# A graph layer's segment sums on one core: how TensorE and VectorE read the step table, and where the one-hot rows live

## The diff under test

The table of places becomes 32-bit words in place of 16-bit ones. TensorE reads it in two loads for each quad, each with the four words (16 bytes) of two steps, in place of one load with eight 16-bit words; both loads now stand ahead of the quad's wait and its four matmuls, where the one load stood between the second and third matmul of the quad before. The ring of one-hots grows from 12 to 24 (six quads); 16 of the 24 share memory with dT, the operand of the product stage, so VectorE waits for the last product before it fills the third quad. VectorE's two limits are packed, and those of two units (six quads) share one 32-bit word, so one load per six quads stands in place of four. The small one-row tables move into unused columns of w_all.

```diff
 UNITS = QUADS // 3
+LOAD = 2
+LOADS = -(-STEPS // LOAD)
...
-O_RING = 12
+O_RING = 24
+O_OWN = 8
...
+        one_hot = sb("one_hot", [P, O_OWN + 2 * K, P])
+        dT = one_hot[:, O_OWN:, :].rearrange("p (a k) n -> p a (k n)", a=2)
         outr = sb("outr", [P, 3, K, C])
-        one_hot = sb("one_hot", [P, O_RING, P])
 
...
+        need_up, need_down, clear_up, clear_down = (carve(UNITS, I32) for _ in range(4))
+        unit_two = carve(2 * (UNITS + 1), I32).rearrange("p (w u) -> p w u", w=2)
...
-        rels = sb("rels", [1, TILES // HT], I32)
-        starts = sb("starts", [1, 2], I32)
-
-        step_at = sb("step_at", [1, STEPS, 2], I16)
-        clear_up, clear_down = sb("clear_up", [1, UNITS], I32), sb("clear_down", [1, UNITS], I32)
-        done_at = sb("done_at", [1, 2, (BANKS + 1) // 3], I32)
-        need_up, need_down = sb("need_up", [1, UNITS], I32), sb("need_down", [1, UNITS], I32)
-        free_up, free_down = sb("free_up", [1, AG - 1], I32), sb("free_down", [1, AG - 1], I32)
+
+        spares = Arena(w_all, 2 * R * C + 4 * C)
+
+        def spare(n):
+            return spares.carve(n, I32)[0:1]
+
+        rels, starts = spare(TILES // HT), spare(2)
+
+        step_at = sb("step_at", [1, LOADS * LOAD, 2], I32)
+
+        hold = spare(2 * ((UNITS + 1) // 2)).rearrange("p (w u) -> p w u", w=2)
+        done_at = spare(2 * ((BANKS + 1) // 3)).rearrange("p (w u) -> p w u", w=2)
+        free_up, free_down = spare(AG - 1), spare(AG - 1)
...
+                V.tensor_scalar(step_at[:, 0:STEPS, 1], row_c[o], float(C), None, ALU.mult)
+                V.tensor_copy(need_up[o], units(row_a)[:, :, 11])
+                V.tensor_copy(need_down[o], units(row_a)[:, :, 0])
+                V.tensor_copy(clear_up[o], units(b_of)[:, :, 11])
+                own.done(V.tensor_copy(clear_down[o], units(b_of)[:, :, 0]))
...
+                V.tensor_scalar(need_up[o], need_up[o], 1.0, None, ALU.add)
+                V.tensor_scalar(need_down[o], need_down[o], -1.0, float(AG), ALU.mult, ALU.add)
+                V.tensor_scalar(clear_up[o], clear_up[o], 256.0, 256.0, ALU.mult, ALU.add)
+                V.tensor_scalar(clear_down[o], clear_down[o], -256.0, 256.0 * BANKS, ALU.mult, ALU.add)
+                own.done(V.memset(unit_two[o], 0))
+                V.tensor_tensor(unit_two[o, 0, 0:UNITS], need_up[o], clear_up[o], ALU.add)
+                own.done(V.tensor_tensor(unit_two[o, 1, 0:UNITS], need_down[o], clear_down[o], ALU.add))
+                pairs = unit_two[o].rearrange("p w (u n) -> p w u n", n=2)
+                own.done(V.tensor_scalar(hold[:, :, :], pairs[:, :, :, 1], 16, None, ALU.logical_shift_left))
+                own.done(V.tensor_tensor(hold[:, :, :], hold[:, :, :], pairs[:, :, :, 0], ALU.bitwise_or))
...
-            def one_hots(layer, q):
                 if q % 3 == 0:
                     u = q // 3 if layer == 0 else UNITS - 1 - q // 3
-                    need, clear = ((need_up, clear_up), (need_down, clear_down))[layer]
-                    groups = dve.value_load(need[0:1, u:u + 1], min_val=1, max_val=AG)
-                    fours = dve.value_load(clear[0:1, u:u + 1], min_val=1, max_val=BANKS)
-                    dve.wait_ge(S["ready"][layer], groups)
+                    if word is None or u % 2 == layer:
+                        word = dve.value_load(hold[0:1, layer, u // 2:u // 2 + 1], min_val=0, max_val=(1 << 31) - 1)
+                    held = word >> (16 * (u % 2))
+                    dve.wait_ge(S["ready"][layer], held & 255)
                     alone(dve, S["dve_ticks"])
-                    dve.wait_ge(S["clear"][layer], fours)
+                    dve.wait_ge(S["clear"][layer], (held >> 8) & 255)
                     alone(dve, S["dve_ticks"])
-                wait(dve, S["added"][layer], q - 2)
+                if q == O_OWN // 4:
+
+                    for h in range(2):
+                        dve.wait_ge(S[("M", "M2")[layer]][h], len((ITEMS1, ITEMS2)[layer]))
+                wait(dve, S["added"][layer], q - O_RING // 4 + 1)
                 for k, b, step in quad_steps(layer, q):
                     ins = V.tensor_scalar(one_hot[:, b, :], n_no[:, :], near[:, step:step + 1], inv[:, step:step + 1],
                                           ALU.is_equal, ALU.mult)
                 ins.then_inc(S["hot"][layer], 1)
-
-            for q in range(QUADS):
-                one_hots(0, q)
+                return word
+
+            def all_one_hots(layer):
+                word = None
+                for q in range(QUADS):
+                    word = one_hots(layer, q, word)
+
+            all_one_hots(0)
...
-            def places_of(layer, q):
-
-                sq = q if layer == 0 else QUADS - 1 - q
+            def places_of(u):
+
                 _, at = nc.values_load_multi_w_load_instructions(
-                    step_at[0:1, 4 * sq:4 * sq + 4, :].rearrange("p s v -> p (s v)"), engines=[mybir.EngineType.PE],
-                    min_val=0, max_val=(4 * RING - 1) * C, skip_runtime_bounds_check_because="places modulo 32")
+                    step_at[0:1, LOAD * u:LOAD * u + LOAD, :].rearrange("p s v -> p (s v)"),
+                    engines=[mybir.EngineType.PE], min_val=0, max_val=(4 * RING - 1) * C,
+                    skip_runtime_bounds_check_because="places modulo 32")
                 return at
 
             def adds(layer):
 
-                after = places_of(layer, 0)
                 for q in range(QUADS):
-                    at = after
+                    at, u = {}, None
+                    for _, _, step in quad_steps(layer, q):
+                        if step // LOAD != u:
+                            u = step // LOAD
+                            at[u] = places_of(u)
                     pe.wait_ge(S["hot"][layer], q + 1)
-                    for n, (k, b, step) in enumerate(quad_steps(layer, q)):
-                        v = 2 * (step % 4)
-                        ins = T.matmul(sums[:, bass.ds(at[v + 1], C)], one_hot[:, b, :], eg_flat[:, bass.ds(at[v], C)],
+                    for k, b, step in quad_steps(layer, q):
+                        v = 2 * (step % LOAD)
+                        t, to = at[step // LOAD][v:v + 2]
+                        ins = T.matmul(sums[:, bass.ds(to, C)], one_hot[:, b, :], eg_flat[:, bass.ds(t, C)],
                                        start=False, stop=False, skip_group_check=True)
-                        if n == 1 and q + 1 < QUADS:
-                            after = places_of(layer, q + 1)
                     ins.then_inc(S["added"][layer], 1)
```

More of the change, by code:

```diff
@@ L172, in build @@
         xr = sb("xr", [P, X_RING, K, C])
-        dT = sb("dT", [P, 2, GROUP])
+        one_hot = sb("one_hot", [P, O_OWN + 2 * K, P])
+        dT = one_hot[:, O_OWN:, :].rearrange("p (a k) n -> p a (k n)", a=2)
         outr = sb("outr", [P, 3, K, C])
-        one_hot = sb("one_hot", [P, O_RING, P])
         class Arena:
@@ L907, in step_places @@
                 own.done(V.tensor_copy(row_c[o], row_b[o]))
-                V.tensor_scalar(step_at[:, :, 0], row_c[o], float(C), None, ALU.mult)
+                V.tensor_scalar(step_at[:, 0:STEPS, 0], row_c[o], float(C), None, ALU.mult)
                 own.done(V.tensor_copy(row_b[o], b_of[o]))
@@ L911, in step_places @@
                 own.done(V.tensor_copy(row_c[o], row_b[o]))
[L912 to L923, removed]
@@ L924, in step_places @@
-                V.tensor_scalar(clear_up[:, :], clear_up[:, :], 1.0, None, ALU.add)
-                own.done(V.tensor_scalar(clear_down[:, :], clear_down[:, :], -1.0, float(BANKS), ALU.mult, ALU.add))
+                V.tensor_scalar(step_at[:, 0:STEPS, 1], row_c[o], float(C), None, ALU.mult)
[3 more added lines that the diff above has]
+                own.done(V.tensor_copy(clear_down[o], units(b_of)[:, :, 0]))
@@ new lines, in step_places @@
+                V.tensor_scalar(need_up[o], need_up[o], 3, None, ALU.logical_shift_right)
+                V.tensor_scalar(need_down[o], need_down[o], 3, None, ALU.logical_shift_right)
+                V.tensor_scalar(clear_up[o], clear_up[o], 2, None, ALU.logical_shift_right)
+                own.done(V.tensor_scalar(clear_down[o], clear_down[o], 2, None, ALU.logical_shift_right))
+                V.tensor_scalar(need_up[o], need_up[o], 1.0, None, ALU.add)
+                V.tensor_scalar(need_down[o], need_down[o], -1.0, float(AG), ALU.mult, ALU.add)
@@ L983, in _, with one_hots @@
             items1(SWITCH[7], len(ITEMS1))
-            def one_hots(layer, q):
+            def one_hots(layer, q, word):
                 if q % 3 == 0:
                     u = q // 3 if layer == 0 else UNITS - 1 - q // 3
-                    need, clear = ((need_up, clear_up), (need_down, clear_down))[layer]
-                    groups = dve.value_load(need[0:1, u:u + 1], min_val=1, max_val=AG)
-                    fours = dve.value_load(clear[0:1, u:u + 1], min_val=1, max_val=BANKS)
```

(15 more changed lines are left out.)

## The computation

```python
def _rgcn_layer(x, src, dst, edge_type, w_rel, root, bias):
    N = x.shape[0]
    seg = dst * NUM_REL + edge_type
    xs = x[src]
    sums = jax.ops.segment_sum(xs, seg, num_segments=N * NUM_REL)
    cnt = jax.ops.segment_sum(jnp.ones(seg.shape, x.dtype), seg, num_segments=N * NUM_REL)
    mean = (sums / jnp.maximum(cnt, 1.0)[:, None]).reshape(N, NUM_REL, -1)
    return jnp.einsum('nrd,rdo->no', mean, w_rel) + x @ root + bias
...
h = jnp.maximum(_layernorm(x, axis=-1), 0.0)
edge_type = jnp.argmax(msg[:, NODE_EMB_DIM:-NODE_EMB_DIM], axis=1).astype(jnp.int32)
h = jax.nn.relu(_rgcn_layer(h, src, dst, edge_type, w_rel1, root1, b1))
return x + _rgcn_layer(h, src, dst, edge_type, w_rel2, root2, b2)
```

## The kernel as it stood

| | before |
|---|---|
| median of 3 runs | 1662.07 us |
| the profiled execution | 1661.63 us, span 1659.6 us |
| granted TensorE clock, mean | 0.754 |
| TensorE matmul busy | 1167.2 us, 70% |
| VectorE busy | 894.0 us, 54% |
| ScalarE busy | 709.7 us, 43% |
| GpSimd busy | 824.0 us, 50% |
| chain that ended last | TensorE 37%, issue 19%, GpSimd 8%, DMA 5% |

### One profiled run, no edit

The page is one execution under the profiler, slowest core; times in us unless marked ns, Lnnn a source line. Parts: engine busy times, 40 slices in busy tenths (PEclk is TensorE's granted clock), DMA queues, the critical chain, the costliest instruction groups (busy, mean ns, idle before and its releaser), DMA issues.

```text
span 1659.6 us, 25553 instructions
## 1 busy us (share of the span) xinstructions
PE 1167.2 (70%) x6406; PEld 1015.1 (61%) x6406; DVE 894.0 (54%) x3216; ACT 709.7 (43%) x1773; POOL 824.0 (50%) x810
## 2 busy tenths in 40 slices
PE   0595777777796666676667788887766666666666
PEld 0364666777775655566556788777745555555555
DVE  6998999777744333433433565554423333333332
ACT  0595867999983222222222333332312222222221
POOL 0305887777155444353530777777447344443420
PEclk9997978999996555555665899988975555555565
DMA  7002666765433444332321666799825555333322
GB/s 190 20 1 77 181 180 199 243 196 172 136 108 118 153 153 153 117 99 92 98 87 73 190 204 202 219 311 303 277 86 163 149 143 149 103 97 92 90 76 76
DMA packets 211312, 239.58 MB, mean 144 GB/s; under 512 B 19120, under 2 KB 173162, under 8 KB 210922
## 3 DMA queue, kind: packets, MB, share of 16 engines
q1 hardware_dynamic: 185832, 185.99, 35.2%
q0 software_dynamic: 25344, 51.96, 12.5%
HBM read 139.20 MB, written 98.68 MB: 143 GB/s over the span
## 4 chain that ended last, share of the span: by engine, by line
PE 37%; issue 19%; POOL 8%; DMA 5%; DVE 0%; SPq 0%; ACT 0%; ACTq 0%; DVEq 0%; POOLq 0%
PE sums L1317 34%; POOL eg L567 8%; DMA xr<-pre 4%; PE sums L1197 2%; PE sums L1183 1%; DVE outr L1030 0%; DMA eg<-pre,src_pre 0%; DMA slots<-outr 0%; DMA pre<-acc 0%; SPq L370 0%; SPq L484 0%; DVE one_hot L1000 0%; ACT dT L1151 0%; ACT acc L1131 0%; DVE outr L1028 0%
## 5 line engine op out<-in xcount | busy, mean ns | idle before, releaser
L1317 PE MATMUL sums<-eg,one_hot 128*128 x2344 | 565.6, 417 | 279.0 <-issue 266.8
L1317 PEld LDWEIGHTS sums<-eg,one_hot 128*128 128x128 f32 x2344 | 487.5, 308 | 358.3 <-issue 358.3
L1000 DVE TENSOR_SCALAR one_hot<-n_no,near,inv 128x128 f32<-128x128 f32 x1172 | 328.5, 354 | 529.5 <-PE sums L1317 490.4
L567 POOL DMA_INDIRECT eg<-slots,place x392 | 373.2, 952 | 479.9 <-PE sums L1317 286.2
L1197 PE MATMUL sums<-w_all,dT 128*128 128x128 f32 (+1 forms) x2400 | 368.0, 307 | 87.6 <-ACT outr L1079 39.2
L1197 PEld LDWEIGHTS sums<-w_all,dT 128*128 128x128 f32 x2400 | 331.7, 205 | 120.1 <-issue 105.3
L1131 ACT ACTIVATE acc<-sums 128x512 f32<-128x512 f32 x196 | 117.0, 597 | 592.3 <-PE sums L1317 592.3
L567 POOL DMA_INDIRECT eg<-in_x,src_all x200 | 223.0, 1115 | 134.7 <-DVE src_all L743 70.6
L567 POOL DMA_INDIRECT eg<-pre,src_pre x200 | 208.6, 1043 | 115.4 <-issue 60.1
L1151 ACT ACTIVATE dT<-sums,b1c 128x512 f32<-128x512 f32 x150 | 95.6, 684 | 201.0 <-PE sums L1183 200.9
L1121 ACT ACTIVATE sums<-acc 128x512 f32<-128x512 f32 x196 | 116.7, 600 | 41.8 <-PE sums L1297 14.5
(11 more groups left out here) (198 smaller groups left out, 754.4 us busy)
## 6 DMA issues: line engine op xcount, KB each, us to landing
xr<-in_x SPq DMA_DIRECT2D x96, 512.0 KB, 5.0
slots<-outr SPq DMA_DIRECT2D x52, 512.0 KB, 3.3
pre<-acc SPq DMA_DIRECT2D x49, 512.0 KB, 2.9
out_rows<-acc SPq DMA_DIRECT2D x48, 512.0 KB, 3.3
pre<-outr SPq DMA_DIRECT2D x19, 512.0 KB, 3.7
acc<-pre SPq DMA_DIRECT2D x19, 512.0 KB, 5.3
xr<-pre SPq DMA_DIRECT2D x19, 512.0 KB, 7.8
spill<-outr SPq DMA_DIRECT2D x19, 512.0 KB, 4.9
```

Source lines behind the costliest of these rows:

```text
L567: pool.indirect_dma_start(eg[:, e % 4, k, :], None, table, bass.IndirectOffsetOnAxis(ap=rows[:, K * e + k:K * e + k + 1], axis=0)).then_in ...
L1000: ins = V.tensor_scalar(one_hot[:, b, :], n_no[:, :], near[:, step:step + 1], inv[:, step:step + 1], ALU.is_equal, ALU.mult)
L1317: ins = T.matmul(sums[:, bass.ds(at[v + 1], C)], one_hot[:, b, :], eg_flat[:, bass.ds(at[v], C)], start=False, stop=False, skip_group_chec ...
```

## A guess before measuring

TensorE's sequencer, reading places, was taken to bound the adding stages at 2.81 us a quad; 2.1 us plus 0.15 us gives 2.25 us, removing 294 x 0.56 = 165 us: 1500 us predicted, range 1395 to 1640 us.

## Timing with the edit

New time over old: 0.791, so faster.

The changed kernel takes 1315.12 us (median of 4 runs, 1312.44 to 1317.02) against 1662.17 us: a ratio of 0.791, 95% interval 0.789 to 0.793. That is 347 us less, where 165 us were forecast, and outside the range of 1395 to 1640 us.

What follows compares the result with a forecast made beforehand.

Steps and rivals of the forecast that it cites:

- TensorE was bound by reading the places, not by its matmuls: In the two adding stages, TensorE's sequencer sets 2.81 us a quad; the matmuls are busy only 1.90 us.
- a period that stayed at 2.51 us whatever the clock: In the adding stages, a burst of 0.97 us is followed by no earlier start than one of 1.78 us.
- a first burst half as long as the others: A stage's first burst holds four records, later ones eight, so the gap lies where places are read, in mid-quad.
- the price of two loads and the dispatch: Per quad on TensorE: two loads at about 0.5 us each and the dispatch of four matmuls take about 2.1 us.
- the matmuls' floor: In the adding stages, matmuls bind below 1.90 us a quad at this clock, bounding the gain near 268 us.
- the clock's rise: Exception to the bound near 268 us: TensorE's granted clock, near 0.58, might rise; no size or chance given.
- the long third quads: About every third quad takes 3.38 us, where VectorE reads two limits; the extra 0.87 us, halved, leaves 0.15 us a quad.
- the ring: In the adding stages, the longer ring alone gives little: VectorE needs 1.4 us a quad and waits for TensorE.

## Review

### Why the forecast had the right cause and half the gain

**The cause.** The forecast was 165 us less, and the kernel took 347 us less, 1315.12 us. The time went with the width of the words in the table that TensorE reads into registers. The load of eight 16-bit words, once a quad, took 1.92 us of sequencer time; the two loads of four 32-bit words that replace it take 0.33 us each. The 32-bit table with its two loads, put alone into the kernel with a ring of 12 and the old limits, took 1312.97 us, as fast as the whole change with 1315.12 us. The whole change with the 16-bit table and its single load in mid-quad put back took 1662.87 us, the same as the kernel before within 0.2%. And the whole change with nothing but the word width put back to 16 bits took 1700.84 us. With 32-bit words, one load of eight for each quad (1311.74 us) did as well as two of four.

**Right: TensorE was bound by reading the places, not by its matmuls.** The forecast read this from a period that stayed at 2.51 us whatever the clock, and from a first burst half as long as the others. In the kernel before, the quads after a burst at the faster clock and after one at the slower clock are equally long (615.81 to 618.33 and on to 620.84 us):

```profile
615.81 0.97 PEld L1317 LDWEIGHTS sums<-eg,one_hot 128*128 128x128 f32 x8 [1.78 <-issue]
618.33 1.78 PEld L1317 LDWEIGHTS sums<-eg,one_hot 128*128 128x128 f32 x8 [1.55 <-issue]
620.84 1.35 PEld L1317 LDWEIGHTS sums<-eg,one_hot 128*128 128x128 f32 x6 [0.73 <-issue]
```

The view by time shows only gaps under "issue"; the text ahead of the forecast took that for loads that are not recorded. They are recorded, and the view of the load's own line gives 1.92 us. Readers can find the same from the Trainium skill, page "Perfetto Trace Analysis", section "Sequencer Loop": the sequencer reads instructions in turn, pushes those for the engine into its queue and executes the control ones itself. By that rule, a long register load shows as an engine with nothing pushed to it, and the trace agrees with gaps of 0.7 to 2.4 us.

**Wrong step: the price of two loads and the dispatch.** The forecast put one load of four 32-bit words at about 0.5 us and two of them with the dispatch of four matmuls at 2.1 us, so the dispatch at 1.1 us. It had bounded the old load by 2.51 - 0.97 = 1.5 us, what a burst leaves of the period, as if the load began when the burst ended. It begins while the burst still runs: it took 1.92 us, and all the rest of the quad 2.51 - 1.92 = 0.59 us. That rest is nearly the same in the other forms: 0.60 us with eight 32-bit words in one load (1.19 us less a load of 0.59 us), and with two loads of 0.33 us about 0.65 us of 1.31 us, of which 0.06 us lie between the two. So of the 2.1 us the two loads were 0.34 us too high (0.66 us in place of 1.0 us) and the dispatch about 0.45 us (0.65 us in place of 1.1 us). Over 294 quads that is 100 us and 132 us; the long loads and the gathers, below, took some of it back.

By the load, a 16-bit word costs 0.23 us and a 32-bit word 0.065 us, with some 0.05 us for the load itself. The Trainium skill, page "Runtime: NRT & Kernel Launch", section "Instruction fetch mechanics", gives about 200 ns for each register that such a load fills from HBM. The table here lies in SBUF: its 16-bit words are near that figure with 233 ns, its 32-bit words far below it with 65 ns. Why the narrow words are dear stays open.

**Wrong step: the matmuls' floor.** The forecast held that below 1.90 us a quad the matmuls would bind, at a granted clock near 0.58, which bounded the gain near 268 us. It named the clock's rise as a way round this and gave it no weight in the sum. But the low clock went with the gaps: with idle stretches of 0.7 to 2.4 us between bursts the granted clock was 0.59 and 0.57, with most of them cut to 0.34 us it was 0.96 and 0.93, and with 16-bit words in two loads and gaps of 0.83 us it was 0.50. A burst that takes 1.78 us at the lower level (1.2 GHz) takes 0.97 us at the full one (2.4 GHz), and the floor of 1.90 us went with it. The Trainium skill says the same in "TensorE: Matmul & The Clock Gate", "Part 1: The HAM clock gate": the array falls to half speed after idling and returns to the full one when kept busy; the trace agrees. The floor was also too high for the lower level. Some quads of the changed kernel ran there, without a gap (window, us, PE busy, PEld busy, granted clock, DMA share, GB/s):

```profile
1072.80:1077.80 5.00, 5.00 (x23) 5.00 (x24) 0.50 0.38 113
```

24 weight loads are three quads, 1.67 us each. So by these rows the cheaper loads take a short quad from 2.51 to 1.67 us even at the lower clock, and the clock gives the rest, to 1.31 us. For the kernel before the clock was worth nothing.

**Wrong step: the long third quads.** Their extra 0.87 us was put down to VectorE's reads of its limits, and half of it was to go with the packing. But each of these reads took 0.31 us, in an engine that waited 490 us for TensorE. With the packed limits and the old table the third quads still took 3.38 us and the kernel 1662.87 us. What is long is one of TensorE's own register loads in three: 2.63 us ahead of the long quad at 700.38 us and 1.92 us ahead of the short one. These loads added 88 us in the kernel before, 0.30 us a quad, and still add 64 us in the changed one, 0.22 us a quad where the forecast left 0.15 us. Why they are long was not found. They keep their places whatever VectorE reads, which points to TensorE's own stream of instructions; this is argued, not shown.

**Right, with a small weight: the ring.** The longer ring was held to give little, since VectorE waited for TensorE. It gave nothing that can be measured: 1312.97 us without it and without the packing, 1315.12 us with both.

**What bounds it now.** The average quad takes 1.66 us. The short quad is 1.31 us of it and the long loads 0.22 us. The rest, 0.13 us a quad or 38 us in all, is mostly the gathers: GpSimd's 196 for each layer at 0.965 us and 0.30 us between them need 248 us, and the second stage takes 256 us. With half of them left out the kernel took 1281.97 us, with stages of 220 and 241 us in place of 232 and 256. So about 33 us are held back by the gathers, a limit that the forecast did not name.

### What to carry to other kernels

A table that TensorE's sequencer reads into registers should hold 32-bit words: the eight places of a quad cost 1.3 us more as 16-bit words, half of the loop. When gaps before an engine are all put down to issue and the period does not follow the engine's clock, take the price of the register loads from the view of their line; they can overlap the matmuls, so the gap alone gives it too low and leaves too much for the rest. Expect TensorE's clock to come back once the gaps are gone: then the floor has to be taken at the full clock. After that, look for the next engine with a fixed rate; here GpSimd's 1.26 us a gather.

### What the hardware showed that was not expected

A register load from SBUF took TensorE 0.98 us for four 16-bit words, 1.45 us for six and 1.92 us for eight, but 0.33 us for four 32-bit words and 0.59 us for eight: 0.23 us a word against 0.065 us. Halving the bytes of the table made it three times as dear. A further load of the same words costs 0.12 to 0.15 us a quad. And one load in three of the old form takes 0.3 to 1.6 us more than the others whatever VectorE does; in the changed kernel the long ones still take about 0.5 us more in the first adding stage and 0.6 us in the second (medians). The cause of that stays open.
